# Attention output in fp32, fc2 in three fp16 products, last step of the normalisations on ScalarE, in a four-stage transformer kernel

## What was changed

The output projection of the attention takes vhat in fp32 with fp32 weights; the split of vhat and of Wo is gone. fc2 takes its input (gelu of fc1) and its weights as high and low fp16 parts: ScalarE writes gelu into one of two fp32 buffers and casts it, VectorE subtracts. The last step of all four normalisations moves from VectorE to ScalarE, as a scaled copy with a bias (minus mean times inverse root) that GpSimd makes, and GpSimd adds the epsilon. The buffers between silu, product and low part are three and not two. The lists of steps of all engines are ordered anew, and fc2's weights are loaded ahead of fc1's.

```diff
-    "wk": (KD, D, False, WS), "wv": (KD, D, False, WS), "wq": (KD, D, False, WS), "wo": (KD, D, False, WS),
+    "wk": (KD, D, False, WS), "wv": (KD, D, False, WS), "wq": (KD, D, False, WS), 
     "up0a": (KD, UPA * P, True, 1.0), "up0b": (KD, (NUP - UPA) * P, True, 1.0), "dn0": (KH, D, True, 1.0),
     "wssm": (KD, CSSM, False, WS), "wz": (KD, DI, False, WS), "fc1": (KD, INTER, False, WS),
-    "up1": (KD, NUP * P, False, 1.0),
+    "fc2": (KF, D, False, WS), "up1": (KD, NUP * P, False, 1.0),
     "dn1": (KH, D, False, 1.0)}
-DIRECT = {"wout": (KI, D), "fc2": (KF, D)}
+DIRECT = {"wout": (KI, D), "wo": (KD, D)}
 EXACT = (("up0a", "up0b", "dn0"), ("up1", "dn1"))
 
 STAGES = {
     "wk": ("stage_b", 0, ()), "wv": ("stage_b", KD * D, ()), "wq": ("stage_b", 2 * KD * D, ()),
-    "wo": ("stage_b", 3 * KD * D, ()), "up0a": ("stage_a", 0, ()), "up0b": ("stage_a", KD * UPA * P, ()),
+    "up0a": ("stage_a", 0, ()), "up0b": ("stage_a", KD * UPA * P, ()),
     "dn0": ("stage_c", 0, ()), "wssm": ("decay", 0, ()), "wz": ("decay", (NT - 1) * NH * P, ()),
-    "fc1": ("stage_a", 0, ("up0b",)), 
+    "fc1": ("stage_a", 0, ("up0a", "up0b")), "fc2": ("stage_b", 0, ("wk", "wv", "wq")),
     "up1": ("stage_a", 0, ("fc1",)), "dn1": ("stage_c", 0, ("dn0",))}
...
     "pe": [
-        ("k", 0), ("v", 0), ("q", 0), ("k", 1), ("v", 1), ("out", 0), ("tr", 0), ("q", 1), ("up0", 0, 0),
-        ("up0", 0, 1), ("out", 1), ("up0", 0, 2), ("restsum", 0), ("up0", 0, 3), ("branch", 0), ("tr", 1),
+        ("k", 0), ("v", 0), ("q", 0), ("out", 0), ("k", 1), ("v", 1), ("q", 1), ("tr", 0), ("out", 1), ("up0", 0, 0),
+        ("up0", 0, 1), ("up0", 0, 2), ("up0", 0, 3), ("restsum", 0), ("branch", 0), ("up0", 0, 4), ("up0", 0, 5),
+        ("tr", 1), ("down0", 0), ("up0", 1, 0), ("up0", 1, 1), ("up0", 1, 2), ("up0", 1, 3), ("up0", 1, 4),
+        ("up0", 1, 5), ("hs", 0), ("down0", 1), ("join", 0), ("small", 0), ("z", 0), ("bc", 0, 0), ("bc", 0, 1),
+        ("hs", 1), ("bc", 0, 2), ("z", 1), ("decays", 0), ("spread", 0), ("small", 1), ("bc", 1, 0), ("z", 2),
+        ("pairs", 0), ("z", 3), ("spread", 1), ("bc", 1, 1), ("decays", 1), ("ds", 0), ("pairs", 1), ("yi", 0),
+        ("fc1", 0), ("bc", 1, 2), ("spread", 2), ("yx", 1), ("fc1", 1), ("yi", 1), ("turned", 0), ("fc1", 2),
+        ("fc1", 3), ("pairs", 2), ("fc1", 4), ("ds", 1), ("spread", 3), ("turned", 1), ("fc1", 5), ("fc1", 6),
+        ("pairs", 3), ("yx", 2), ("ds", 2), ("fc1", 7), ("wout", 0), ("yi", 2), ("fc2", 0), ("yx", 3), ("yi", 3),
+        ("turned", 2), ("fc2", 1), ("turned", 3), ("tq", 0), ("restsum", 1), ("wout", 1), ("branch", 1),
         ("up1", 0, 0), ("up1", 0, 1), ("up1", 0, 2), ("up1", 0, 3), ("tq", 1), ("up1", 0, 4), ("up1", 0, 5),
-        ("up1", 1, 0), ("up1", 1, 1), ("down1", 0), ("up1", 1, 2), ("up1", 1, 3), ("up1", 1, 4), ("down1", 1),
+        ("up1", 1, 0), ("up1", 1, 1), ("up1", 1, 2), ("down1", 0), ("up1", 1, 3), ("up1", 1, 4), ("down1", 1),
         ("up1", 1, 5), ("down1", 2), ("down1", 3), ("join", 1),
     ],
...
     "act": [
+        ("hi", "wk"), ("split", 0), ("hi", "wv"), ("hi", "wq"), ("k", 0), ("hi", "up0a"), ("split", 1),
+        ("rest", "up0a"), ("hi", "up0b"), ("k", 1), ("xa", 0), ("hi", "dn0"), ("tr", 0), ("hi", "wssm"), ("hi", "wz"),
+        ("rest", "up0b"), ("up0", 0, 0), ("up0", 0, 1), ("rest", "dn0"), ("uph0", 0, 1), ("up0", 0, 2),
+        ("uph0", 0, 2), ("up0", 0, 3), ("xa", 1), ("uph0", 0, 3), ("uph0", 0, 4), ("up0", 0, 4), ("up0", 0, 5),
+        ("uph0", 0, 5), ("tr", 1), ("hi", "fc1"), ("up0", 1, 0), ("uph0", 1, 1), ("up0", 1, 1), ("up0", 1, 2),
+        ("up0", 1, 3), ("uph0", 1, 2), ("up0", 1, 4), ("uph0", 1, 3), ("uph0", 1, 4), ("hat", 0), ("up0", 1, 5),
+        ("uph0", 1, 5), ("hs", 0), ("small", 0), ("z", 0), ("dte", 0), ("dt", 0), ("hat", 1), ("bc", 0, 0), ("hs", 1),
+        ("step", 0), ("bc", 0, 1), ("hi", "fc2"), ("bc", 0, 2), ("small", 1), ("z", 1), ("decays", 0), ("dte", 1),
+        ("z", 2), ("dt", 1), ("bc", 1, 0), ("wout",), ("z", 3), ("step", 1), ("bc", 1, 1), ("decays", 1), ("silu", 0),
+        ("x2", 0), ("silu", 1), ("silu", 2), ("silu", 3), ("fc1", 0), ("bc", 1, 2), ("fc1", 1), ("hi", "up1"),
+        ("turned", 0), ("fc1", 2), ("fc1", 3), ("fc1", 4), ("turned", 1), ("hi", "dn1"), ("fc1", 5), ("fc1", 6),
+        ("fc1", 7), ("rest", "up1"), ("rest", "dn1"), ("x2", 1), ("ynorm", 0), ("turned", 2), ("turned", 3),
+        ("tq", 0), ("up1", 0, 0), ("up1", 0, 1), ("ynorm", 1), ("up1", 0, 2), ("uph1", 0, 1), ("tq", 1),
+        ("uph1", 0, 2), ("up1", 0, 3), ("uph1", 0, 3), ("up1", 0, 4), ("up1", 0, 5), ("uph1", 0, 4), ("uph1", 0, 5),
+        ("up1", 1, 0), ("up1", 1, 1), ("uph1", 1, 1), ("up1", 1, 2), ("uph1", 1, 2), ("up1", 1, 3), ("uph1", 1, 3),
+        ("up1", 1, 4), ("uph1", 1, 4), ("up1", 1, 5), ("uph1", 1, 5), ("last", 0), ("last", 1), ("last", 2),
+        ("last", 3),
...
     "dve": [
+        ("lo", "wk"), ("split", 0), ("lo", "wv"), ("lo", "wq"), ("v", 0), ("cum", 0), ("vh", 0), ("lo", "up0a", 0),
+        ("lo", "up0a", 1), ("split", 1), ("res", 0), ("stats", "attn", 0), ("v", 1), ("cum", 1), ("vh", 1),
+        ("lo", "up0b", 0), ("lo", "up0b", 1), ("tr", 0), ("lo", "up0b", 2), ("res", 1), ("lo", "dn0", 0),
+        ("lo", "dn0", 1), ("lo", "dn0", 2), ("stats", "attn", 1), ("up0", 0, 0), ("up0", 0, 1), ("exact", 0),
+        ("up0", 0, 2), ("up0", 0, 3), ("lo", "wssm", 0), ("lo", "wz"), ("up0", 0, 4), ("up0", 0, 5), ("tr", 1),
+        ("sum0", 0), ("up0", 1, 0), ("stats", "ffn0", 0), ("up0", 1, 1), ("up0", 1, 2), ("up0", 1, 3),
+        ("lo", "wssm", 1), ("lo", "fc1", 0), ("up0", 1, 4), ("lo", "wssm", 2), ("up0", 1, 5), ("lo", "fc1", 1),
+        ("hsl", 0), ("sum0", 1), ("stats", "ffn0", 1), ("small", 0), ("dtr", 0), ("dt", 0), ("lo", "fc1", 2),
+        ("hsl", 1), ("spread", 0), ("small", 1), ("dtr", 1), ("pairs", 0), ("dt", 1), ("lo", "fc2"), ("lo", "fc1", 3),
+        ("spread", 1), ("state", 0), ("pairs", 1), ("y", 0), ("spread", 2), ("fc1", 0), ("y", 1), ("fc1", 1),
+        ("pairs", 2), ("fc1", 2), ("lo", "up1", 0), ("fc1", 3), ("state", 1), ("spread", 3), ("fc1", 4), ("fc1", 5),
+        ("state", 2), ("lo", "dn1", 0), ("lo", "up1", 1), ("lo", "up1", 2), ("lo", "up1", 3), ("lo", "dn1", 1),
+        ("lo", "dn1", 2), ("lo", "up1", 4), ("pairs", 3), ("fc1", 6), ("fc1", 7), ("y", 2), ("fc2", 0), ("sumy", 0),
+        ("stats", "ssm", 0), ("y", 3), ("tq", 0), ("exact", 1), ("fc2", 1), ("sumy", 1), ("stats", "ssm", 1),
+        ("up1", 0, 0), ("up1", 0, 1), ("up1", 0, 2), ("tq", 1), ("up1", 0, 3), ("up1", 0, 4), ("up1", 0, 5),
+        ("up1", 1, 0), ("up1", 1, 1), ("sum1", 0), ("up1", 1, 2), ("up1", 1, 3), ("stats", "ffn1", 0), ("up1", 1, 4),
+        ("sum1", 1), ("up1", 1, 5), ("stats", "ffn1", 1), ("sum1", 2), ("stats", "ffn1", 2), ("sum1", 3),
+        ("stats", "ffn1", 3),
...
     "pool": [
+        ("res", 0), ("res", 1), ("uph0", 0, 1), ("uph0", 0, 2), ("uph0", 0, 3), ("uph0", 0, 4), ("uph0", 0, 5),
+        ("uph0", 1, 1), ("root0", 0), ("uph0", 1, 2), ("uph0", 1, 3), ("uph0", 1, 4), ("uph0", 1, 5), ("root0", 1),
+        ("twice", 0), ("twice", 1), ("xdt", 0), ("xdt", 1), ("xw", 0), ("xw", 1), ("x2", 0), ("xdt", 2), ("dx", 0),
+        ("dx", 1), ("gate", 0), ("dx", 2), ("xdt", 3), ("gate", 1), ("rms", 0), ("xw", 2), ("gate", 2), ("dx", 3),
+        ("sumy", 0), ("gate", 3), ("rms", 1), ("x2", 1), ("sumy", 1), ("uph1", 0, 1), ("uph1", 0, 2), ("uph1", 0, 3),
+        ("uph1", 0, 4), ("uph1", 0, 5), ("uph1", 1, 1), ("uph1", 1, 2), ("uph1", 1, 3), ("uph1", 1, 4),
+        ("uph1", 1, 5), ("sum1", 0), ("sum1", 1), ("sum1", 2), ("sum1", 3),
...
-        attn_w = [sb(f"attn_w_{part}", [P, 4, KD, D], F16) for part in ("hi", "lo")]
+        attn_w = sb("attn_w", [P, 2, 4, KD, D], F16)
         ffn0_w = sb("ffn0_w", [P, 2 * (KD * NUP * P + KH * D)], F16)
         hi, lo = {}, {}
-        for j, n in enumerate(("wk", "wv", "wq", "wo")):
-            hi[n], lo[n] = (attn_w[part][:, j] for part in range(2))
+        for j, n in enumerate(("wk", "wv", "wq")):
+            hi[n], lo[n] = (attn_w[:, part, j] for part in range(2))
...
-        vhh, vhl = place(6 * T, [KD, S], F16), place(6 * T + T // 2, [KD, S], F16)
         bc32 = place(0, [1 + GH, S])
+        gl32 = place(5 * S, [2, S])
...
+        nmr = {n: sb(f"nmr_{n}", [P, NT]) for n in ("ffn1", "ssm", "ffn0", "attn")}
+        sg, h32 = sb("sg", [P, 3, HT]), sb("h32", [P, 3, HT])
...
-        ygt = sb("ygt", [P, KI, S])
-        gl = ffn0_w[:, 0:2 * KF * S].bitcast(F32).rearrange("p (k s) -> p k s", k=KF)
+        ygt = attn_w[:].rearrange("p t w k d -> p (t w k d)").bitcast(F32).rearrange("p (k s) -> p k s", k=KI)
+        glh, gll = (ffn0_w[:, part * KF * S:(part + 1) * KF * S].rearrange("p (k s) -> p k s", k=KF)
+                    for part in range(2))
...
-            load("wo")
+            load_direct("wo")
...
-            for n in ("wk", "wv", "wq", "wo"):
-                sp.wait_ge(lo_done[n], 1)
-            load_direct("fc2")
```

(157 more changed lines are left out.)

26 lines of the change are left out of this document (5 added, 21 removed), and 37 rows, old and new, of the table STEPS.

## The program it belongs to

```python
# per sequence: x is (512, 256), layernorm without weights unless given
q, k, v = x @ Wq.T, x @ Wk.T, x @ Wv.T
vhat = q * cumsum(k * v, axis=0) * (16 / 512)
x = layernorm(x + vhat @ Wo.T)
# gated layer with integer weights, 704 hidden channels
g, u = qlinear(x, gate), qlinear(x, up)            # W = (wq - 128) * scale
x = layernorm(x + qlinear(silu(g) * u, down))
# state space layer and MLP side by side
hs = layernorm(x) * ln_w + ln_b
z, xb, B, C, dt = split(hs @ W_in)                 # 8 heads of 64, 2 groups
y = scan(exp(dt * A), dt * xb, B, C) + D * xb      # done in 4 chunks of 128 tokens
yg = y * silu(z)
attn = (yg * rsqrt(mean(yg**2) + eps) * norm_w) @ W_out
mlp = gelu(hs @ fc1_w + fc1_b) @ fc2_w + fc2_b     # 256 -> 1024 -> 256
x = layernorm(attn + mlp + x)
# gated layer with ternary weights, 704 hidden channels
x = layernorm(x + ((silu(g * gs) * (u * us)) @ down.T) * ds)
```

## Baseline

| | before |
|---|---|
| time, median of 3 runs | 150.41 us (149.41 to 150.44) |
| the profiled execution's own time | 149.81 us |
| its span in the trace, slowest core | 147.6 us |
| TensorE busy | 124.1 us (84%) |
| VectorE busy | 104.5 us (71%) |
| ScalarE busy | 78.5 us (53%) |
| GpSimd busy | 51.1 us (35%) |
| TensorE's granted clock, 20 to 30 us | 0.68 |
| TensorE busy, 0 to 20 us / 20 to 60 us | 12.64 / 33.51 us |
| TensorE busy, 60 to 120 us | 60.00 us |
| TensorE busy, 120 to 135 us / 135 us to the end | 13.46 / 4.46 us |

### Its profile

One profiled execution on the slowest core, in us unless ns is written; L12 is line 12 of the kernel. 1 busy time (PEld: TensorE's weight loads), 2 busy tenths in 40 slices (PEclk: granted clock), 3 DMA queues, 4 the chain that ended last, 5 costly groups with the idle time before them and its releaser, 6 DMA issues.

```text
span 147.6 us, 2442 instructions; the slowest of 8 cores (145.9 to 147.6 us)
## 1 busy us (share of the span) xinstructions
PE 124.1 (84%) x852; PEld 95.8 (65%) x852; DVE 104.5 (71%) x241; ACT 78.5 (53%) x142; POOL 51.1 (35%) x76
## 2 busy tenths in 40 slices
PE   6697329989968769999999999999999999699700
PEld 4385227878745447687577648578988888489500
DVE  0469898887987872785979376995298326787891
ACT  3554459767299547656950579061009623666100
POOL 7200020055057010208087299700063301546340
PEclk9999965999999999999999999999999999999985
DMA  4999999960000000000005950000000000000103
GB/s 127 202 288 332 305 323 213 307 259 8 4 2 0 4 0 4 0 0 4 0 0 159 238 216 0 0 0 0 0 4 0 0 0 0 0 4 0 35 9 107
DMA packets 3982, 11.64 MB, mean 79 GB/s; under 512 B 512, under 2 KB 2048, under 8 KB 3584
## 3 DMA queue, kind: packets, MB, share of 16 engines
q1 hardware_dynamic: 3968, 11.44, 26.1%
HBM read 10.92 MB, written 0.52 MB: 78 GB/s over the span
## 4 chain that ended last, share of the span: by engine, by line
PE 63%; DVE 16%; DMA 4%; issue 4%; ACT 4%; POOL 3%; SPq 2%; POOLq 0%; DVEq 0%
PE bank L426 30%; PE bank L477 14%; PE bank L603 5%; DMA stage_b<-in_wo 4%; PE bank L594 3%; PE bank L585 2%; DVE h L984 2%; PE bank L613 2%; PE bank L621 2%; PE bank L485 2%; DVE xa L943 2%; PE bank L642 1%; ACT hh L782 1%; DVE stats_attn L929 1%; DVE r L953 1%
## 5 line engine op out<-in xcount | busy, mean ns | idle before, releaser
L1199 POOL TENSOR_TENSOR hl<-h,hh 128x256 f16<-128x256 f32 x20 | 15.5, 782 | 22.6 <-ACT hh L782 22.5
L766 ACT ACTIVATE sg<-bank,cols 128x256 f32<-128x256 f32 x20 | 9.3, 471 | 9.6 <-PE bank L426 9.4
L477 PE MATMUL bank<-stage_b,ffn_w 128*128 128x256 f32 x64 | 14.1, 379 | 0.0
L984 DVE SCALAR_TENSOR_TENSOR h<-bank,cols,sg 128x256 f32<-128x256 f32 (+1 forms) x24 | 11.2, 480 | 3.7 <-POOL hl L1199 1.9
L477 PEld LDWEIGHTS bank<-stage_b,ffn_w 128*128 128x128 f32 x64 | 12.1, 190 | 1.7
L426 PE MATMUL bank<-th,ffn_w 128*128 128x256 f16 x60 | 12.9, 287 | 0.0
L1266 POOL TENSOR_TENSOR yy<-yy,zs 128x512 f32<-128x512 f32 x4 | 5.7, 1426 | 17.2 <-DVE yy L1122 16.3
L426 PE MATMUL bank<-tl,ffn_w 128*128 128x256 f16 x44 | 11.1, 282 | 0.0
L426 PE MATMUL bank<-th,up_hi 128*128 128x256 f16 x44 | 9.9, 273 | 0.9 <-DVE tl L881 0.9
L841 ACT ACTIVATE ffn_w<-bank,cols 128x512 f32<-128x512 f32 x8 | 5.2, 681 | 9.7 <-PE bank L426 9.7
L426 PE MATMUL bank<-early,attn_w_hi 128*128 128x256 f16 x48 | 9.2, 298 | 1.4 <-DVE early L881 1.4
(11 more groups left out here) (201 smaller groups left out, 351.3 us busy)
## 6 DMA issues: line engine op xcount, KB each, us to landing
stage_c<-in_dn SPq DMA_DIRECT2D x2, 768.0 KB, 11.5
stage_a<-in_up SPq DMA_DIRECT2D x1, 1408.0 KB, 8.6
stage_b<-in_fc SPq DMA_DIRECT2D x1, 1024.0 KB, 19.1
...
```

Of the source, the lines that this page charges most:

```text
L477: last = mm(dst[:, j * D:(j + 1) * D], act32[:, k, tile_tokens(i)], direct[w][:, k, :], start=k == 0 and j == 0, stop=k == nk - 1, skip_gr ...
L766: nc.scalar.activation(sg[:, q % 2, :], src[:, 0:HT], ACT.Silu, scale=scale[:, 2 * p:2 * p + 1]).then_inc(f["sg"], 1)
L984: v.scalar_tensor_tensor(out=h32[p0:P, q % 2, :], in0=src[p0:P, c0:c0 + HT], scalar=scale[p0:P, t:t + 1], in1=sg[p0:P, q % 2, :], op0=ALU. ...
L1199: g.tensor_tensor(hl[:, p, tokens(h)], h32[:, q % 2, :], hh[:, p, tokens(h)], ALU.subtract).then_inc(f["hl"], 1)
```

## Timing with the edit

New time over old: 0.959, so faster.

The changed kernel takes 143.89 us (median of 4 runs, 142.82 to 144.93) against 150.01 us of the kernel before beside it (4 runs): a ratio of 0.959, 95% interval 0.951 to 0.968, or 6.1 us. In some executions of either kernel the cores of one die, or of both, show a lower granted clock and the time is several per cent longer; every median, ratio and difference here leaves such executions out. The profiled execution took 142.82 us; its span is 141.1 us, 6.5 us under the 147.6 us of before. TensorE is busy for 120.2 us (124.1 before), VectorE for 100.9 (104.5), ScalarE for 92.6 (78.5) and GpSimd for 57.5 (51.1).

A forecast was written before the change was run, and what follows sets the result against it. The prediction took TensorE as saturated from about 60 to 120 us; 150.4 - 3.3 (fc2) + 1 (waits) - 1.5 (start) - 1 (gated layers) = 145.6, stated as 145.4 us, range 142.6 to 148.8.

The forecast's parts named there:

- the largest term: State space stage: fc2 as three fp16 products, 13.8 to 10.5 us, removes 3.3 us from saturated TensorE.
- the tail: Kernel end: small chain lengthens (0.54 us per root), but last rows no longer queue on VectorE; net nothing.
- 1 us of new waits: State space stage: added casts and subtractions may make TensorE wait in bunches, returning about 1 us.
- room on average: State space stage: VectorE, busy 15.83 of 20.00 us, has average room for about 5.6 and 2.8 us of added work.
- a danger: Whole kernel: new orders make in-order engines wait on each other and TensorE starve, ending at 152.5 us; slower 0.07.
- the first half's chain: Attention, ahead of out 0: without vhat's cast and subtraction (0.44, 0.70 us), the chain shortens by 0.9 us or more.
- the whole start: Attention start: shorter chain, q1 filling the transpose wait, and about 0.5 us per awaited normalisation; 1.5 us net saved.
- its worst case: Gated layers and between fc1 tiles: TensorE starves and its clock falls, ending at 152.5 us; slower 0.07.
- the two reasons given for 1 us: Both gated layers: three silu buffers and fewer VectorE passes together save 1 us.

## Review

### Why the prediction was right in its time, and which of its steps were not

The forecast was 145.4 us, range 142.6 to 148.8, with 0.83 on faster by more than 1%. The change gave 143.9 us against 150.0 us. The direction, the range and the largest term held. Several smaller terms did not, and that the sum came so near is in part luck: against the forecast's terms the state space stage gave 2.9 us more and the tail 0.8 us more, the attention with the first gated layer 1.2 us less and the second gated layer 0.8 us less.

**The main cause: fc2 in fp16 products, on an engine that has no slack.** In the state space stage TensorE was busy for all but 1.8 of 72.8 us before and all but 0.1 of 67.6 us after, so its work counts in full. Each half of fc2 went from 6.91 to 5.24 us, 3.34 us together; forecast were 3.3. With fc2 alone put back to fp32 in the changed kernel the time was 147.3 us, 3.4 us more, and on every core it took 70.8 us and not 67.4 us from the first product of the stage to the first of the next. This is more than half of the 6.1 us.

**The forecast charged 1 us of new waits in that stage. There were none to speak of.** The stage went from 72.8 to 67.6 us, with TensorE busy for 67.5 of them, although ScalarE had 8.8 us and VectorE 1.5 us more to do there. But this was no matter of room on average, as the forecast argued. fc2 in fp16 put alone into the old orders made the kernel slower, 154.5 us against 149.9. With the largest added step moved it was 154.3 us against 150.2. In that second run TensorE stood for 4.0 us waiting for ScalarE, which stood behind gelu steps that waited for VectorE, and in the 10 us behind this wait it was granted 0.71 of the full clock and not 1.00, about 2.9 us more by estimate. The changed kernel hides the same work because its lists are ordered for it. Whether another small rearrangement of the old lists would also have held fc2's saving was not found out; two places were tried.

**What the forecast did not see: product forms and orders pay only together.** It priced the parts one by one and named the new orders only as a danger. With every other part of the change undone, the new orders took 153.6 us, 3.8 us slower than the kernel before. So the danger it named was real, and it is the other parts of the change, taken together, that avoid it.

**The attention output was mis-sized as a part.** The forecast gave the first half's chain 0.9 us and the whole start 1.5 us. In the old orders fp32 alone gave 1.1 us (148.8 against 149.9). In the changed kernel, going back to fp16 products cost 3.7 us: with the output projection of the first half ahead of the second half's k, v and q, TensorE waited 3.3 us with nothing else in reach (1.7 us in the changed kernel), and the second half's projection started 4.4 us later. The fp32 product itself took TensorE 1.97 us and not 1.47, which is small beside the VectorE steps that disappear from the chain.

**The clock was left out of these prices.** The forecast named a falling clock only as a part of its worst case. Before the change TensorE stood for 4.1 to 4.4 us waiting for the first half's normalised rows, and from 20 to 25 us its granted clock was 0.50 to 0.72 on all cores; the changed kernel waits 0.8 us there (1.7 us on one core) and had 1.00 on six cores of eight. Over the first 49 us the clock rose from 0.93 to 0.97 of full speed. With fp16 products for the attention output put back, seven cores fell to 0.50 to 0.73 from 15 to 20 us, and the 36 products of the second half's k, v and q took 5.6 us and not 4.1 on the slowest core; the one core that kept 1.00 had a span of 142.4 us, the others 144.8 to 145.4. With fp32 alone in the old orders the wait of 4.1 us or more was still there, the clock behind it was 0.50 to 0.88, and the gain was only 1.1 us. No run held the clock fixed, so its own share of the 6.1 us stays open.

**The stall at the branch was missed.** The first gated layer exists in two forms, and TensorE branches between them. The kernel before stood for 1.8 us shortly after the join. The changed kernel stands for 1.3 us at the branch instead, where its list has no product any more between the sum that decides the branch and the branch itself; that this is the reason was not tested. On the slowest core of each, all five experiments with the new orders have a stall of 1.3 to 1.8 us there and none after the join; the three with the old orders stall for 0.8 to 1.8 us after the join. The Trainium skill, "Runtime: NRT & Kernel Launch", section "Instruction fetch mechanics", says that a branch breaks the sequential prefetch of instructions and can cost a fetch from memory. A stall that ends on nothing but issue, just behind a join or a branch, fits that; no run here separated the fetch from the wait for the decision. Stage by stage this moves 1.8 us out of the state space stage and 1.3 us into the first: the state space stage's 5.2 us are 3.3 for fc2 and 1.8 for the stall. The attention and the first gated layer gained 0.8 us in spite of the new stall, about 2.2 us without it, against the 2 us or so that the forecast's terms give for them.

**The gated layers: of the two reasons given for 1 us, the third buffer gave its share and the lighter VectorE nothing.** With two silu buffers in place of three the changed kernel took 145.0 us, 1.2 us more. Taking the last step of the normalisations off VectorE, the other reason, gave nothing in the sum: with epsilon and last step back on VectorE the time was 144.0 us, though VectorE was busy for 9.2 us more. It was a balance. The move let the state space layer start 1.0 us earlier (mean of the cores), and made the second gated layer 0.9 us longer (18.2 against 17.3 us between its first and last product), since TensorE waited 1.2 us there for rows normalised on ScalarE and 0.3 us for rows normalised on VectorE. So that stretch grew by the change, from 17.6 to 17.9 us.

**The tail was given as no change and shrank by 0.8 us.** From the start of the last matmul to the end of the last normalised tile it is as long as before, 4.6 us and 4.7 us. But before, the last three tiles came out together and their stores queued, the last issue ending 1.4 us after the last tile; now the tiles come 1.4 us apart and it ends 0.35 us after.

The parts undone one at a time (3.4, 3.7, 0.1 and 1.2 us) add up to 8.4 us, and all of them undone cost 9.7 us; the remaining 1.3 us were not traced. The orders' own share can't be given as one number, since it is a loss of 3.8 us with the old forms of the work. What both new product forms would give together in the old orders was not run.
